# Attention with fp32 products in blocks of two steps, and a different division of the softmax sums between GpSimd and TensorE

**Profile.** The page is one execution under the profiler, slowest core; times in us unless marked ns, Lnnn a source line. Parts: engine busy times, 40 slices in busy tenths (PEclk is TensorE's granted clock), DMA queues, the critical chain, the costliest instruction groups (busy, mean ns, idle before and its releaser), DMA issues. The chain is left out here.

```text
span 4978.7 us, 75024 instructions
## 1 busy us (share of the span) xinstructions
PE 4504.4 (90%) x23536; PEld 2685.6 (54%) x23536; DVE 3061.2 (61%) x5274; ACT 2216.9 (45%) x4027; POOL 2013.3 (40%) x724
## 2 busy tenths in 40 slices
PE   7978999997789979999999999999997748998998
PEld 5864444445568854444444444444442527776876
DVE  4435666653533338777677777777772556766776
ACT  1213555552221104566565555656654114544554
POOL 0011233231000015777676666666775122433445
PEclk8988999999899988999999999999998869999999
DMA  4564443405455560222222222222211553232332
GB/s 142 185 166 92 103 92 83 104 15 194 167 187 174 172 170 13 54 52 53 53 52 53 53 52 53 60 53 61 62 24 60 205 185 100 85 101 95 100 103 100
DMA packets 328348, 489.06 MB, mean 98 GB/s; under 512 B 22440, under 2 KB 188328, under 8 KB 321832
## 3 DMA queue, kind: packets, MB, share of 16 engines
q1 hardware_dynamic: 318472, 468.01, 33.8%
q10 hardware_dynamic: 7232, 8.40, 0.5%
q0 software_dynamic: 2304, 8.39, 0.4%
HBM read 315.91 MB, written 168.82 MB: 97 GB/s over the span
## 5 line engine op out<-in xcount | busy, mean ns | idle before, releaser
L830 DVE TENSOR_REDUCE cross_neg_max<-cross_scores 128x1 f32<-128x512 f32 x2048 | 1287.1, 679 | 512.9 <-PE cross_scores L667 509.3
L783 ACT ACTIVATE cross_probs<-cross_shifted 128x512 f32<-128x512 f32 x2048 | 1118.3, 596 | 863.5 <-PE cross_shifted L681 804.3
L628 POOL TENSOR_TENSOR cross_partial<-cross_partial,cross_probs 128x2048 f32<-128x2048 f32 x256 | 1172.2, 4579 | 21.6 <-POOL cross_partial L628 0.5
L681 PE MATMUL cross_shifted<-cross_q_stack,cross_k_stack 98*128 98x512 f32 x2048 | 883.9, 439 | 22.9 <-issue 18.9
L667 PE MATMUL cross_scores<-cross_k_stack,cross_q_stack 96*128 96x512 f32 x2048 | 828.0, 419 | 35.0 <-DMA cross_v<-v 33.0
L681 PEld LDWEIGHTS cross_shifted<-cross_q_stack,cross_k_stack 98*128 98x128 f32 x2048 | 384.2, 190 | 709.3 <-ACT cross_probs L783 610.7
L783 ACT ACTIVATE self_probs<-self_shifted 128x512 f32<-128x512 f32 (+3 forms) x768 | 365.8, 491 | 425.7 <-PE self_shifted L684 307.4
L695 PE MATMUL cross_out<-cross_probs,cross_v 128*32 128x512 f32 x4096 | 550.6, 610 | 0.0
L830 DVE TENSOR_REDUCE self_neg_max<-self_scores 128x1 f32<-128x128 f32 (+7 forms) x512 | 378.7, 753 | 267.7 <-PE self_scores L671 259.9
L667 PEld LDWEIGHTS cross_scores<-cross_k_stack,cross_q_stack 96*128 96x128 f32 x2048 | 398.6, 195 | 154.7 <-DVE cross_neg_max L830 70.0
L626 POOL TENSOR_TENSOR cross_partial<-cross_probs 128x2048 f32<-128x2048 f32 x32 | 146.7, 4584 | 607.5 <-ACT cross_probs L783 607.5
(11 more groups left out here) (206 smaller groups left out, 6610.2 us busy)
## 6 DMA issues: line engine op xcount, KB each, us to landing
cross_k_stack<-k_hi SPq DMA_DIRECT2D x32, 1024.0 KB, 19.2
experts_yt_hi<-y_hi SPq DMA_DIRECT2D x64, 512.0 KB, 3.8
experts_yt_lo<-y_lo SPq DMA_DIRECT2D x64, 512.0 KB, 4.8
self_q_stack<-q_hi SPq DMA_DIRECT2D x32, 512.0 KB, 6.9
self_k_stack<-k_hi SPq DMA_DIRECT2D x32, 512.0 KB, 15.5
out_a_in<-attn SPq DMA_DIRECT2D x16, 1024.0 KB, 9.6
x<-out_y SPq DMA_DIRECT2D x16, 1024.0 KB, 5.3
kv_x_in<-in_ctx SPq DMA_DIRECT2D x16, 1024.0 KB, 5.8
```

The lines of the kernel that those rows point to most:

```text
L628: nc.gpsimd.tensor_tensor(partial[:, :, first(e):], partial[:, :, first(e):], own, ALU.add).then_inc(pool_added.sem, 1)
L681: mm = nc.tensor.matmul(shifted[n % SHIFTED][:, f:], k_st[0:98, w, h, kt * P:(kt + 1) * P], q_st[0:98, w, h, qb * QB + f:(qb + 1) * QB], s ...
L783: nc.scalar.activation(probs[:, e % PB, h, f:], shifted[n % SHIFTED][:, f:], ACT.Exp).then_inc(exped.sem, 1)
L830: nc.vector.tensor_reduce(neg_max[:, column(a), half:half + 1], scores[n % (SLOTS * ROUNDS) % AHEAD][:, 0:width], AX.X, ALU.max, negate=Tr ...
```

**Old kernel.**

| what | before |
|---|---|
| median of 3 runs | 4992.22 us (4989.56 to 4994.02) |
| profiled execution, time / span | 4980.31 us / 4978.7 us |
| TensorE matmul busy | 4504.4 us (90%) |
| VectorE / ScalarE / GpSimd busy | 3061.2 / 2216.9 / 2013.3 us |
| self attention, first shifted product to last copy of the output | 407.3 to 1142.2 us |
| cross attention, first shifted product to last copy of the sum | 1896.8 to 3819.7 us |
| cross: maxima on VectorE (L830), x2048 | 1287.1 us busy, 679 ns each |
| cross: reciprocals on VectorE (L849), x256 | 137.1 us busy, 540 ns each |
| cross: exponentials on ScalarE (L783), x2048 | 1118.3 us busy, 596 ns each |
| cross: idle time of TensorE before the shifted products / the scores | 22.9 / 35.0 us |

**Task.**

```python
x = x + self_attention(layernorm(x))        # causal, keys = 1024
x = x + cross_attention(layernorm(x), ctx)  # keys = 2048
x = x + moe_ffn(layernorm(x))

def attention(Q, K, V):                     # (batch, head, position, 32)
    scores = einsum('bhqd,bhkd->bhqk', Q, K) / sqrt(32)
    attn = softmax(scores, axis=-1)         # causal mask in the self attention
    return einsum('bhqk,bhkd->bhqd', attn, V)
```

**Modification.**

`values` is called for two steps at once, at each even step, and `sums` for two steps at once, at each odd step. GpSimd adds up key tiles 0 to 5 and 8 to 13 of the 16 in the cross attention (10 tiles before, now 12), and tiles 0, 1, 4 and 5 of blocks with 8 tiles in the self attention (before: 0, 2, 4 and 6). The first add of a block takes two neighbouring tiles. In the cross attention `probs` has 6 buffers in place of 4 and `partial` 2 in place of 1, and the sum is closed 4 steps after the block's end in place of 2 (self attention: 2 in place of 1); `out_sb` has two buffers in both. In the self attention the score pieces are at most 512 keys wide in place of 1024 (48 pieces per round in place of 32), so that three buffers of scores and three of shifted products fit in PSUM in place of two each.

```diff
@@ -396,23 +396,28 @@
 
     QB = 512
     SETS = keys // P
-    WIDE = 1024 if causal else 512
+    WIDE = 512
     HALVES = keys // WIDE
-    SHIFTED = 2 if causal else 3
-    AHEAD = 2 if causal else 3
+    SHIFTED = 3
+    AHEAD = 3
     PER_GROUP = 1 if causal else 2
     BUFS = 4 // PER_GROUP
     ROUNDS = 4
     PASSES = BATCH * HG * PER_GROUP // ROUNDS
-    NPIECE = 32 if causal else 16 * HALVES
+    parts_of = [(h, qt, half, min(WIDE, (qt + 1) * P - half * WIDE)) for h in range(4) for qt in range(8)
+                for half in range(qt // 4 + 1)] if causal else \
+               [(h, qt, half, WIDE) for h in range(4) for qt in range(4) for half in range(HALVES)]
+    NPIECE = len(parts_of)
     TURN = NPIECE
     SLOTS = NPIECE + 1
     LEAD = NPIECE // 4
-    COLS = 32 if causal else 16
-    PB = 4
-    PARTIAL_LAG = 1 if causal else 2
+    QTILES = 8 if causal else 4
+    COLS = 4 * QTILES
+    PB = 4 if causal else 6
+    NPARTIAL = 1 if causal else 2
+    SUM_LAG = 2 if causal else 4
     PARTS = 4 if causal else 8
-    SCALE_LAG = PARTIAL_LAG + 2 + PARTS // 2
+    SCALE_LAG = SUM_LAG + 2 + PARTS // 2
 
     def blocks(r):
         return (0, 1) if causal else (r % 2,)
@@ -447,10 +452,18 @@
     def ends_block(e):
         return steps[e][2] == sets_of(steps[e][1]) - 1
 
+    def pool_tiles(qb):
+
+        return {4: (), 8: (0, 1, 4, 5), 16: (0, 1, 2, 3, 4, 5, 8, 9, 10, 11, 12, 13)}[sets_of(qb)]
+
     def by_pool(e):
 
+        return steps[e][2] in pool_tiles(steps[e][1])
+
+    def starts_sum(e):
+
         _, qb, kt = steps[e]
-        return kt % 2 == 0 and sets_of(qb) == 8 or kt % 4 != 1 and kt < 13 and sets_of(qb) == 16
+        return kt == min(k for k in range(sets_of(qb)) if k not in pool_tiles(qb))
 
     pooled = [e for e in range(NE) if by_pool(e)]
 
@@ -462,7 +475,7 @@
 
     def add_of(e):
 
-        return adds.index(e) if steps[e][2] > 0 else adds.index(e + 2)
+        return adds.index(e) if steps[e][2] > 0 else adds.index(e + 1)
 
     def has_pool(q):
         return sets_of(qblocks[q % NQ][1]) >= 8
@@ -489,12 +502,10 @@
 
     def piece(a):
 
-        if causal:
-            return a // 8, a % 8, 0, (a % 8 + 1) * P
-        return a // (4 * HALVES), a // HALVES % 4, a % HALVES, WIDE
+        return parts_of[a]
 
     def column(a):
-        return a if causal else a // HALVES
+        return parts_of[a][0] * QTILES + parts_of[a][1]
 
     weights = [QB - first(e) for e in range(NS)]
 
@@ -518,11 +529,11 @@
         k_st = sb("k_stack", [P, BUFS, 4, keys], F32R)
         v_sb = sb("v", [P, BUFS, SETS, P])
         probs = sb("probs", [P, PB, 4, QB])
-        partial = sb("partial", [P, 4, QB])
+        partial = sb("partial", [P, NPARTIAL, 4, QB])
...
-        out_sb = sb("out_sb", [P, QB])
+        out_sb = sb("out_sb", [P, 2, QB])
...
@@ -546,12 +557,12 @@
         exped = sig("exped", 4 * NE, SHIFTED)
         pv_done = sig("pv_done", NE, PB)
         pool_added = sig("pool_added", NADD, NADD)
-        block_done = sig("block_done", NPOOL, 1)
+        block_done = sig("block_done", NPOOL, NPARTIAL)
         taken_out = sig("taken_out", NQ, 1)
         taken_sum = sig("taken_sum", NQ, 1)
         sum_done = sig("sum_done", NSUM, NSUM)
         inverted = sig("inverted", PARTS * NQ)
-        scaled = sig("scaled", NQ, 1)
+        scaled = sig("scaled", NQ, 2)
         stored = [sig(f"stored{c}", NQ // 2, 1, step=16) for c in range(2)]
         block = ctx.enter_context(nc.Block())
 
@@ -614,31 +625,34 @@
             pool.wait_ge(filled.sem, 1)
             pool.memset(k_st[96:98, :, :, :].bitcast(F32), 1.0).then_inc(filled.sem, 1)
             pool.wait_ge(filled.sem, 2)
+            pool.memset(neg_max[:, :, :], 3.0e38).then_inc(filled.sem, 1)
+            pool.wait_ge(filled.sem, 3)
 
             def add(it, e):
                 n, q = adds.index(e), qindex(e)
                 pool.wait_ge(exped.sem, exped.at(it, 4 * (e + 1)))
                 pool.wait_ge(pool_added.sem, pool_added.at(it, n))
-                own = probs[:, e % PB, :, first(e):]
-                if steps[e][2] == 2:
-
-                    pool.wait_ge(block_done.sem, block_done.at(it, pool_block(q)))
-                    nc.gpsimd.tensor_tensor(partial[:, :, :], probs[:, (e - 2) % PB, :, :], own, ALU.add).then_inc(pool_added.sem, 1)
+                own = probs[:, e % NE % PB, :, first(e):]
+                total = partial[:, pool_block(q) % NPARTIAL, :, first(e):]
+                if steps[e][2] == 1:
+
+                    pool.wait_ge(block_done.sem, block_done.at(it, pool_block(q) + 1 - NPARTIAL))
+                    nc.gpsimd.tensor_tensor(total, probs[:, (e - 1) % PB, :, :], own, ALU.add).then_inc(pool_added.sem, 1)
                 else:
-                    nc.gpsimd.tensor_tensor(partial[:, :, first(e):], partial[:, :, first(e):], own, ALU.add).then_inc(pool_added.sem, 1)
+                    nc.gpsimd.tensor_tensor(total, total, own, ALU.add).then_inc(pool_added.sem, 1)
 
             def scale(it, q):
                 pool.wait_ge(taken_out.sem, taken_out.at(it, q + 1))
                 pool.wait_ge(inverted.sem, inverted.at(it, PARTS * (q + 1)))
                 pool.wait_ge(stored[q % 2].sem, stored[q % 2].at(it, q // 2))
-                nc.gpsimd.tensor_tensor(mixed[:, q % 2], out_sb[:, :], inv[:, :], ALU.mult).then_inc(scaled.sem, 1)
+                nc.gpsimd.tensor_tensor(mixed[:, q % 2], out_sb[:, q % 2], inv[:, :], ALU.mult).then_inc(scaled.sem, 1)
 
             def one_pass(it, begins, more):
                 for e in range(NE):
+                    if (e >= SCALE_LAG or not begins) and ends_block(e - SCALE_LAG):
+                        scale(it, qindex(e - SCALE_LAG))
                     if e in adds:
                         add(it, e)
-                    if (e >= SCALE_LAG or not begins) and ends_block(e - SCALE_LAG):
-                        scale(it, qindex(e - SCALE_LAG))
                 if not more:
                     scale(it, NQ - 1)
             passes(pool, one_pass)
@@ -662,14 +676,12 @@
                 if a == 0 and q % PER_GROUP == 0:
                     pe.wait_ge(loaded[w].sem, loaded[w].at(it, (q // ROUNDS + 1) * NLOAD))
                 q0 = (blocks(r)[0] * 4 + qt) * P
-                for k0 in range(0, width, 512):
-                    kn = min(512, width - k0)
-                    mm = nc.tensor.matmul(scores[n % (SLOTS * ROUNDS) % AHEAD][:, k0:k0 + kn], q_st[0:96, w, h, q0:q0 + P],
-                                          k_st[0:96, w, h, half * WIDE + k0:half * WIDE + k0 + kn],
-                                          start=True, stop=not (causal and k0 + kn == width))
-                if causal:
-                    mm = nc.tensor.matmul(scores[n % (SLOTS * ROUNDS) % AHEAD][:, width - P:width], ident_b[:, :], mask[:, :],
-                                          start=False, stop=True)
+                at = n % (SLOTS * ROUNDS) % AHEAD
+                diagonal = causal and half * WIDE + width == (qt + 1) * P
+                mm = nc.tensor.matmul(scores[at][:, 0:width], q_st[0:96, w, h, q0:q0 + P],
+                                      k_st[0:96, w, h, half * WIDE:half * WIDE + width], start=True, stop=not diagonal)
+                if diagonal:
+                    mm = nc.tensor.matmul(scores[at][:, width - P:width], ident_b[:, :], mask[:, :], start=False, stop=True)
                 mm.then_inc(scored.sem, 1)
 
             def shift(it, e, h):
@@ -693,34 +705,40 @@
                     pe.wait_ge(taken_out.sem, taken_out.at(it, q))
                 for h in range(4):
                     mm = nc.tensor.matmul(out_ps[32 * h:32 * h + 32, f:], v_sb[:, w, kt, 32 * h:32 * h + 32],
-                                          probs[:, e % PB, h, f:], start=kt == 0, stop=last, skip_group_check=True)
+                                          probs[:, e % NE % PB, h, f:], start=kt == 0, stop=last, skip_group_check=True)
                 mm.then_inc(pv_done.sem, 1)
 
             def sums(it, e):
-                _, qb, kt = steps[e % NE]
-                f, q, last = first(e % NE), qindex(e), ends_block(e % NE)
-                pool = has_pool(q)
-                if kt == pool:
+                f, q, begins = first(e % NE), qindex(e), starts_sum(e % NE)
+                last = ends_block(e % NE) and not has_pool(q)
+                if begins:
 
                     pe.wait_ge(taken_sum.sem, taken_sum.at(it, q))
                 for h in range(4):
-                    mm = nc.tensor.matmul(sum_ps[32 * h:32 * h + 32, f:], ones[:, :], probs[:, e % PB, h, f:],
-                                          start=kt == pool, stop=last and not pool, skip_group_check=True)
+                    mm = nc.tensor.matmul(sum_ps[32 * h:32 * h + 32, f:], ones[:, :], probs[:, e % NE % PB, h, f:],
+                                          start=begins, stop=last, skip_group_check=True)
                 mm.then_inc(sum_done.sem, 1)
 
             def partial_sums(it, q):
```

(73 more changed lines are left out.)

**Forecast.** The prediction took TensorE to set the pace of both attentions. Gains of 189 us (cross) and 56 us (self) make 245 us; less 40 us for bunched VectorE and ScalarE work leaves 205 us: 4787 us, range 4745 to 4850 us.

**Outcome.** Run time went down by 1.7%.

The changed kernel took 4903.47 us (median of 4 runs, 4897.5 to 4905.71) against 4990.89 us before; the ratio is 0.9825, with a 95% interval of 0.9808 to 0.9842. It is 87 us faster where 205 us were forecast, and the time lies above the range.

The account below looks back on a forecast made before the run.

Parts of the forecast that it names:

- sum of gains: TensorE in both attentions: fewer separate fp32 products and two sums moved to GpSimd save 189 + 56 = 245 us.
- price of a change of kind: TensorE: each change between common matmuls and fp32 products, there and back, costs about 0.35 us; 12 fewer per cross block.
- 189 us: Cross attention: 4.2 us from joined products and 1.7 us from two moved sums, 5.9 us in each of 32 blocks.
- deduction for VectorE's bunches: Cross attention: VectorE and ScalarE get work in bunches, so 1.2 us per block, 40 us in all, is taken off.
- 58 us of idle time: Cross attention: TensorE idles only some 58 of 1923 us before its matmuls, so it sets the pace.
- strongest rival: Cross attention: GpSimd falls behind, TensorE waits, a block exceeds 62 us, time 5010 us; chance of slower 0.03.
- 56 us: Self attention: 20 separate fp32 products per round become 10, saving 3.5 us in each of 16 rounds.

**Why the prediction was wrong.**

**The direction was right, the size was more than twice too large.** 205 us were forecast, 87 us measured. The forecast was a sum of gains, 245 us, less 40 us for VectorE and ScalarE. The main cause of the miss: VectorE's maxima of the scores cost 4.8 us of a steady cross block in the new order and 1.2 us in the old one, 3.6 us more in each of 32 blocks, where 1.2 us had been taken off. (A steady block is one without the end of a pass of the loop in it, measured from one copy of the sum to the next; the cost is what went away when each maximum was taken over half the keys.)

**The price of a change of kind held.** The prediction priced each change from float32r tiles of 128 columns to fp32 column groups of 32 and back at 0.35 us, and 512 columns of a second neighbouring product at 0.85 us. In the changed kernel a V block, the products with V of two steps one behind the other, spans 1.86 us where those of one step took 1.00 us. The Trainium skill, page "TensorEngine Tiling (Array Packing)", section "Key Properties", says that a change of the tiling mode drains TensorE; the distances of 0.34 us on both sides of a block, where 0.23 us is common, agree with that.

**Of the sum of gains most came in, once VectorE was out of the way.** With maxima over half the keys in both kernels the times were 4937.9 us in the old order and 4735.0 us in the new one: 203 us of the 245 us. That this is near the forecast total of 205 us is chance, as that total had VectorE's deduction in it. The self attention came in 11 us short. The cross attention gave 155 of 189 us: its steady block fell from 58.2 to 52.7 us, 5.5 us where 5.9 us were forecast, which makes 13 us, and the other 21 us are missing in the blocks with the end of a pass of the loop and at the end of the stage. Why, wasn't tried; GpSimd is a candidate, as it is busy 51.7 us of the block of 52.7 us.

**The step that failed is the deduction for VectorE's bunches: 1.2 us per cross block, and the wrong thing was compared.** The prediction set VectorE's work over a whole block, about 45 us, against 54 us of TensorE, and took the rest for slack. The load was right: VectorE is busy 43.4 us of a steady block of 57.5 us. But VectorE can use slack only as far as the three score buffers reach. In the double steps without a block of sums, TensorE now issues eight pairs of shifted product and score in a row, a score each 0.47 us, and VectorE takes a maximum each 0.6 us. In the step looked at, where reciprocals lie between the maxima, the buffers are full after five scores, and TensorE runs at VectorE's pace; then comes the V block of 1.86 us, in which VectorE drains the buffers and idles 0.47 us. The lost time doesn't come back. Before, at most four pairs ran in a row and the buffers took up most of the difference. In numbers: the maxima cost the old order 59.4 - 58.2 = 1.2 us per steady block, and the new one 57.5 - 52.7 = 4.8 us. The difference, 3.6 us in 32 blocks, is 115 us, and it is nearly all that lies between the 203 us and the 87 us measured. The weight loads of the scores waited 70.0 us in all for maxima before and 251.0 us after, and 18.6 us with the cheap ones. So of the 118 us between forecast and result, 116 - 40 = 76 us are this step and 42 us are gains that didn't come in.

The prediction also took it that TensorE hardly waited before the change, from 58 us of idle time before two groups of its matmuls. Of these 58 us, 33.0 us were one wait for a load before the first scores of the stage, outside the blocks, and the wait of the old order for its maxima, 1.2 us per block, is hidden in the stretched distances of the matmuls.

**That bunching, and not load, was the cause, was shown by taking most of it away.** With the V products single again in the cross attention (and the blocks of sums moved to the end of an odd step), VectorE's work was the same and TensorE's larger by eight changes of kind. The kernel took 4859.0 us, 40 to 44 us less than with double V blocks, and the weight loads of the scores waited 95.9 us for maxima in place of 251.0 us. The steady block fell from 57.5 to 56.9 us although the changes of kind add an estimated 8 x 0.35 = 2.8 us, so the waits of a block fell by about 3.4 us. The changed kernel itself shows the same: a double step with a block of sums in its middle, where only four scores come in a row, took 7.86 us, and 7.84 us with cheap maxima, while one of those without sums took 7.0 us against 5.8 us. So joining the V products in the cross attention lost time, and what the change gained there came from the joined sums and the two tiles moved to GpSimd. Shortening the reciprocals to an eighth of their columns took 1.1 us from a steady block and 23.5 us from the kernel: they fall in the same stretches and make the wait longer, but are the smaller part.

**GpSimd was not the brake that the prediction feared.** The prediction's strongest rival had it hold a cross block above 62 us. With its later adds halved, the steady block stayed at 57.5 us. In the changed kernel it costs only at the end of the stage, where the last blocks have no scores to run beside them: TensorE waits 9.7 us for the last partial sum, and with halved adds the last two copies of the sum came 10.8 us closer together. The prediction had not counted this.

**The self attention came in at 44.6 us against 56 us.** Why 11 us are missing was not tried. The trace shows the waits of its scores' weight loads for the maxima rise a little, from 17.2 us before to 30.0 us after; that this is the cause is not shown (weight loads within the stage, before and then after):

```profile
L667 PEld LDWEIGHTS self_scores<-self_k_stack,self_q_stack 96*128 96x128 f32 x708 | 128.2, 196 | 21.9 <-DVE self_neg_max L830 17.2
```

```profile
L681 PEld LDWEIGHTS self_scores<-self_k_stack,self_q_stack 96*128 96x128 f32 x708 | 139.0, 199 | 33.6 <-DVE self_neg_max L851 30.0 <-issue 0.7 <-DVE self_neg_rows L863 0.2
```

**The clock took a smaller share.** About every third steady cross block of the changed kernel takes 59.1 in place of 57.5 us. Once per block TensorE waits until VectorE has finished the last maxima of a round, before it turns them into rows: 0.94 us in the old order, 1.31 us in the new one, 0.54 us in the new one with cheap maxima (in blocks from the middle of the stage). Behind that wait the V block took 1.92 us in most blocks of the changed kernel, and 3.3 to 3.6 us in 10 of 32, among them all those of 59.1 us, with the granted clock at its lower level:

```profile
2184.83 0.33 PE L672 MATMUL cross_scores<-ident,cross_neg 128*128 128x128 f32 x1 [1.31 <-DVE cross_neg L858]
2184.92 0.49 PE L693 MATMUL cross_shifted<-cross_q_stack,cross_k_stack 98*128 98x512 f32 x1
2185.34 3.58 PE L707 MATMUL cross_out<-cross_probs,cross_v 128*32 128x512 f32 x16
```

```profile
2185.40:2188.80 3.40, 3.40 (x17) 0.54 (x16) 0.45 (x2) 0.60 (x1) 3.40 (x1) 0.51 0.00 0
2244.50:2246.40 1.90, 1.90 (x18) 0.46 (x17) 0.47 (x2) 0.60 (x1) 1.90 (x1) 1.00 0.01 4
```

The last two rows are this V block and the one at the same place of the next block; the third number from the right is the granted clock, 0.51 and 1.00 (1.00 is 2.4 GHz, and 0.51 is near the lower level of 1.2 GHz). With cheap maxima, and with single V products (wait of 0.93 us), no steady block was lengthened so. In the changed kernel the 8 blocks of 59.1 us make 8 x 1.6 = 13 us. Why the clock fell behind some of these waits and not behind others of the same length stays open.

**What to carry to other kernels.**

Where a producer and a consumer on two engines are close in rate, compare them over the longest run that comes without a break, not over the block. A run is free only while the consumer lags by less than the buffers hold. Joining the producer's other work into longer blocks makes that run longer, and can cost more than the changes of kind that it saves; join what is rare (here the sums, which also give the consumer time), and leave what paces the consumer spread out. Busy shares hide such a wait on TensorE; the distances between starts and the waits of the weight loads show it.

**What the runs showed of the hardware.**

A maximum over 512 columns in PSUM took 678 ns and one over 256 columns 417 ns, so by an estimate from these two a column costs (678 - 417) / 256 = 1.02 ns and the rest is about 156 ns. The Trainium skill, page "VectorE: DVE Perf Modes", section "Why PSUM operands drop a tier", says that fp32 operands in PSUM hold VectorE to its single rate; that the time went with the columns, at one price, agrees with it. No run here took maxima from elsewhere than PSUM for comparison.

At the end of a pass of the loop TensorE stood still for some 4 us, and after it the clock was at its lower level, 1.2 GHz, for some 5 us. Busy time and granted clock of such a place in the changed kernel, in stretches before, in and after the gap:

```profile
3020.00:3028.00 8.00, 7.91 (x37) 3.64 (x36) 6.69 (x12) 5.44 (x11) 7.92 (x2) 1.00 0.01 3
3028.30:3032.10 3.80, 0.00 (x0) 0.00 (x0) 1.18 (x2) 0.22 (x1) 3.72 (x2) 0.96 0.05 13
3032.20:3037.50 5.30, 5.30 (x20) 1.72 (x20) 1.38 (x2) 1.19 (x2) 0.69 (x1) 0.50 0.01 3
3038.00:3046.00 8.00, 8.00 (x49) 3.81 (x49) 4.97 (x8) 4.82 (x9) 2.06 (x1) 0.96 0.88 186
```

The columns are the stretch and its length, then the busy us of TensorE, weight loads, VectorE, ScalarE and GpSimd, each with its number of instructions, the granted clock (1.00 is 2.4 GHz), the DMA share and GB/s. The V block in the third stretch took 3.64 us in place of 1.92 us. The kernel before has such places too: its steady blocks take 59.4 us, and those with the end of a pass 65 to 67.5 us.
